# Relative-position bias lines written by one transfer per head group, with a mirrored bias grid

## The edit

The first and second grid axes run from positive to negative differences. Keys and queries are then read forwards by both phases, the row tiles go through the queries' halves in the other order of names, and the layer's output, which comes out in the queries' mirrored order, is mirrored as ScalarE copies it out of PSUM. With the mirrored table the window moves forwards with x, so one transfer for each group names all 32 windows as overlapping runs: 32 x 252 runs of 32 floats. SyncE issues both, one behind the other, and then the bias loads of both groups; ScalarE issues none.

```diff
-        lines_stored = sem("lines_stored")
-        late_lines_stored = sem("late_lines_stored")
+        lines_stored = [sem(f"lines_stored_{g}") for g in range(G)]
...
-            return r, h, (NHALF - 1 - r) * (NT // NHALF) + t
+            return r, h, r * (NT // NHALF) + t
...
-        def lines_out(eng, g, x, done):
-            src = table_dram.ap().rearrange("h (a w) -> h a w", w=DX)[g * HG:(g + 1) * HG, :, W - 1 - x:2 * W - 1 - x]
-            eng.dma_start(lines_dram.ap()[g, x], src).then_inc(done, 16)
...
-                    sp.dma_start(q_stack[KS + part:KS + part + 1, g, NHALF - 1 - r].bitcast(F32)
+                    sp.dma_start(q_stack[KS + part:KS + part + 1, g, r].bitcast(F32)
...
-                                     lines_dram.ap()[g, :, h, ROWS - 1 - yl:ROWS - 1 - yl + NA]
+                                     lines_dram.ap()[g, :, h, yl:yl + NA]
...
-            for x in range(0, W, 2):
-                lines_out(sp, 0, x, lines_stored)
-            sp.wait_ge(lines_stored, 16 * W)
-            bias_in(0)
-            for x in range(W):
-                lines_out(sp, 1, x, late_lines_stored)
-            sp.wait_ge(late_lines_stored, 16 * W)
-            bias_in(1)
+            for g in range(G):
+                src = bass.AP(tensor=table_dram.ap().tensor, offset=g * HG * DY * DX,
+                              ap=[[1, W], [DX, HG * DY], [1, W]])
+                sp.dma_start(lines_dram.ap()[g].rearrange("x h a w -> x (h a) w"), src).then_inc(lines_stored[g], 16)
+            for g in range(G):
+                sp.wait_ge(lines_stored[g], 16)
+                bias_in(g)
...
-                pe.matmul(psum[:, bank, :], lhsT, back(keys, 0, HALF, N), start=True, stop=True)
-                pe.matmul(psum[:, bank + 1, :], lhsT, back(keys, HALF, HALF, N), start=True,
+                pe.matmul(psum[:, bank, :], lhsT, keys[:, 0:HALF], start=True, stop=True)
+                pe.matmul(psum[:, bank + 1, :], lhsT, keys[:, HALF:N], start=True,
...
-                                               q_stack[:, g, NHALF - 1 - half, 2 * j + i, ::-1],
+                                               q_stack[:, g, half, 2 * j + i, :],
...
-                nc.scalar.copy(o[:, g, half * HALF:(half + 1) * HALF],
-                               psum[:, 4 + half, :]).then_inc(SEMS["o_ready"], 1)
+                nc.scalar.copy(back(o[:, g, :], half * HALF, HALF, N), psum[:, 4 + half, :]).then_inc(SEMS["o_ready"], 1)
...
-            act.wait_ge(table_stored, 32)
-            for x in range(1, W, 2):
-                lines_out(nc.scalar, 0, x, lines_stored)
...
-                        a0 = (H - ROWS - ROWS * t) * W
+                        a0 = ROWS * t * W
...
-                        a0 = (half * (H // NHALF) - ROWS * t + H - ROWS) * W
+                        a0 = (half * (H // NHALF) + ROWS * t) * W
...
-    d = np.arange(1 - side, side, dtype=np.float32)
+    d = np.arange(side - 1, -side, -1, dtype=np.float32)
```

## What the kernel has to compute

```python
def layer0(x, gamma, w_qkv, w_out, cpb):
    xn = (x - mean(x, axis=1)) / sqrt(var(x, axis=1) + 1e-5) * gamma
    q, k, v = split(einsum('oc,bcn->bon', w_qkv, xn), 3)       # 8 heads of 32, n = 1024
    sim = einsum('bhdi,bhdj->bhij', q, k) * 32 ** -0.5
    rel = grid[:, None, :] - grid[None, :, :]                  # 1024 x 1024 pairs of pixels
    rel = sign(rel) * log(abs(rel) + 1)
    bias = mlp(rel)                                            # 2 -> 64 -> 64 -> 8 heads, leaky
    out = einsum('bhij,bhdj->bhdi', softmax(sim + bias[None]), v)
    return einsum('oc,bcn->bon', w_out, out) + x

def layer1(x, Wf, bf, Wg, bg, Wh, bh, gamma):
    attn = softmax((Wf x + bf)^T (Wg x + bg), axis=2)
    return gamma * ((Wh x + bh) attn) + x

out = layer1(layer0(x))
```

## Where the time went without the edit

| what | value |
|---|---|
| time, median of 3 runs | 1791.99 us (1791.25 to 1793.11) |
| the profiled execution's own time | 1792.51 us |
| its span | 1790.7 us |
| TensorE matmul busy | 1590.5 us, 89% |
| VectorE busy | 1478.0 us, 83% |
| ScalarE busy | 1382.0 us, 77% |
| chain that ended last | PE 49%, DVE 24%, issue 18%, SPq 3%, ACT 3%, DMA 2% |
| granted TensorE clock, mean | 0.936 |

### One profiled run, no edit

One profiled execution on the slowest core, in us unless ns is written; L12 is line 12 of the kernel. 1 busy time (PEld: TensorE's weight loads), 2 busy tenths in 40 slices (PEclk: granted clock), 3 DMA queues, 4 the chain that ended last, 5 costly groups with the idle time before them and its releaser, 6 DMA issues.

```text
span 1790.7 us, 18676 instructions
## 1 busy us (share of the span) xinstructions
PE 1590.5 (89%) x5976; PEld 754.6 (42%) x5976; DVE 1478.0 (83%) x2168; ACT 1382.0 (77%) x2033; POOL 7.1 (0%) x5
## 2 busy tenths in 40 slices
PE   6268899899998999889998999989998999989988
PEld 2033334345353444435453443535444453535424
DVE  3157988898988988898888989898888989899853
ACT  2066889778887878878787888888798788889743
POOL 1000000000000000000000000000000000000000
PEclk8577869999999999999999999999999999999999
DMA  3972204320350203501152203502034102500100
GB/s 87 221 173 69 59 1 130 95 59 1 89 157 4 59 1 107 141 24 36 46 159 45 59 1 107 142 1 60 25 117 108 51 10 80 141 4 0 37 12 23
DMA packets 58121, 122.71 MB, mean 69 GB/s; under 512 B 22292, under 2 KB 23828, under 8 KB 58024
## 3 DMA queue, kind: packets, MB, share of 16 engines
q1 hardware_dynamic: 50952, 114.85, 23.3%
q10 hardware_dynamic: 7072, 6.68, 1.5%
HBM read 78.92 MB, written 44.13 MB: 69 GB/s over the span
## 4 chain that ended last, share of the span: by engine, by line
PE 49%; DVE 24%; issue 18%; SPq 3%; ACT 3%; DMA 2%; ACTq 1%; DVEq 0%
DVE biased L1015 13%; PE psum L533 9%; PE psum L608 9%; PE psum L635 8%; PE psum L587 5%; DVE biased L1029 5%; PE psum L413 5%; PE psum L588 4%; PE psum L456 3%; SPq L330 2%; PE psum L490 2%; PE psum L466 1%; ACT biased L829 1%; DMA xn<-in_x_dram 1%; ACT probs L846 1%
## 5 line engine op out<-in xcount | busy, mean ns | idle before, releaser
L1015 DVE CUSTOM_DVE_ANT_0 biased<-psum,bias_lines_sb 128x1024 f32<-128x1024 f32 x512 | 617.3, 1222 | 157.5 <-PE psum L588 150.1
L829 ACT ACTIVATE biased<-biased,nmax 128x1024 f32<-128x1024 f32 x512 | 587.2, 1147 | 140.5 <-DVE nmax L1015 136.1
L846 ACT ACTIVATE probs<-biased 128x1024 f32<-128x1024 f32 x512 | 536.5, 1056 | 127.9 <-DVE biased L1029 107.5
L1029 DVE TENSOR_TENSOR biased<-psum,bias_lines_sb 128x1024 f32<-128x1024 f32 x512 | 598.0, 1220 | 44.7 <-PE psum L608 34.2
L608 PE MATMUL psum<-q_stack,k_stack 98*128 98x512 f32 x1024 | 393.5, 492 | 39.3 <-DVE nmax L1015 16.2
L587 PE MATMUL psum<-k_stack,q_stack 96*128 96x512 f32 x512 | 330.2, 645 | 92.7 <-DVE nmax L1015 48.5
L608 PEld LDWEIGHTS psum<-q_stack,k_stack 98*128 98x128 f32 x1024 | 179.0, 201 | 328.2 <-issue 152.5
L635 PE MATMUL psum<-probs,vT 128*32 128x512 f32 x2048 | 283.5, 623 | 6.1 <-DVE st L896 3.9
L587 PEld LDWEIGHTS psum<-k_stack,q_stack 96*128 96x128 f32 x512 | 99.9, 195 | 277.1 <-DVE nmax L1015 176.4
L588 PE MATMUL psum<-k_stack,q_stack 96*128 96x512 f32 x512 | 211.8, 414 | 0.0
L533 PE MATMUL psum<-probs 128*128 128x512 f32 x384 | 186.6, 592 | 0.0
(11 more groups left out here) (78 smaller groups left out, 1091.0 us busy)
## 6 DMA issues: line engine op xcount, KB each, us to landing
q_stack<-q_parts SPq DMA_DIRECT2D x90, 256.0 KB, 5.5
k_stack<-k_parts SPq DMA_DIRECT2D x45, 512.0 KB, 7.4
q_parts<-st SPq DMA_DIRECT2D x15, 1024.0 KB, 3.9
k_parts<-st SPq DMA_DIRECT2D x15, 1024.0 KB, 4.2
xn<-in_x_dram SPq DMA_DIRECT2D x8, 1024.0 KB, 8.9
x<-in_x_dram SPq DMA_DIRECT2D x8, 1024.0 KB, 9.5
out_dram<-x SPq DMA_DIRECT2D x8, 1024.0 KB, 4.1
bias_lines_sb<-bias_lines SPq DMA_DIRECT2D x32, 240.0 KB, 8.0
```

The lines of the kernel that those rows point to most:

```text
L829: nc.scalar.activation(biased[:, m % BIASED, :], biased[:, m % BIASED, :], ACT.Exp, scale=-1.0, bias=nmax[:, m:m + 1], accum_out=rowsum[:, ...
L846: nc.scalar.activation(probs[:, n % P_SLOTS], biased[:, n % BIASED, :] .rearrange("p (i n) -> p i n", i=2), ACT.Exp).then_inc(SEMS["probs_ ...
L1015: nc.vector.tensor_tensor_reduce(biased[:, m % BIASED, :], pair(bank_of(g, first, ("rows", m))), bias_lines[:, g * HG + h, a0:a0 + N], -1. ...
L1029: nc.vector.tensor_tensor(biased[:, n % BIASED, :].rearrange("p (i n) -> p i n", i=2), psum[:, bank:bank + 2, :], bias_lines[:, g * HG + 2 ...
```

## Expected

Body paced by TensorE and VectorE, first 137 us bound by transfers. Mean product at 81 + 37 = 118 against 136, gain 18 us, less 1 for clock and collisions: 17 us, 1775 us, 1766 to 1785 in 8 of 10 cases.

## Timing with the edit

Run time stayed within half a per cent, down by 0.33%.

The kernel takes 1787.02 us, median of 7 runs (1783.07 to 1790.26), against 1792.07 us before (median of 7); the ratio is 0.9967, with a 95% interval from 0.9955 to 0.9979. It is 5.05 us faster, where 17 were forecast.

What follows compares the result with a forecast made beforehand.

Steps and rivals of the forecast that it cites:

- the price of the collision: Before the first row product: stores meet both groups' early bias loads, so about 5 of ScalarE's 6 us are kept.
- for the clock and for new collisions: Whole kernel: 1 us taken off the 18 us gain for a low clock in the beginning and new collisions.
- The first half of the sum: Start to first row product: ScalarE some 6 us earlier, about 5 us kept, product at 81 us against 86.38.
- The second half: First row product to next image's mean product: some 37 us, 28 to the image's issue and 9.13 to land.
- everything later moves with the mean product: After the next image's mean product: all later work comes earlier with it, a gain of 18 us.
- reading order costs nothing: Body: nothing expected; TensorE's reversed reads already at natural pace, ScalarE's mirrored write 1012 ns against 1004.
- The way to a slower kernel: Start: one transfer of 8,064 128-byte pieces takes some 40 us per group, VectorE starts late, about 1805 us; slower 0.04.

## Looking back

### Why the prediction was wrong

**Main cause.** The change frees two issuing engines, and gives most of it back as contention: with the lines out of the way, SyncE issues the bias loads of both head groups, 32 transfers of 240 KB, by 60.5 us, straight into the time in which the first group's q and k are fetched on ScalarE's queue. There they took 53.5% of the transfer engines' time and left 44.0%, and the q load on which the first product of the attention waits took 28.51 us, with the product at 97.12 us. What met it were in the main the second group's loads, the last in SyncE's queue. With the second group's bias loads held back until that q has landed, and nothing else altered, the load took 12.23 us, the product came at 81.86 us and the kernel took 1770.03 us instead of 1787.02.

**The step that failed** is the price of the collision between the first group's transfers and the bias loads of both groups: ScalarE was to be some 6 us earlier, and the first row product was to keep about 5 of these and come at 81 us. The collision was seen and named, but only for the stores of k and q, at about 1 us, with 1 us more off the total for the clock and for new collisions. The k store took 6.56 us, as before; the q store took 14.38 us against 10.8; the load of q, which wasn't priced at all, took 28.51 us where the kernel before had 12.2 at most, and the product came at 97.12 us. The bytes were there to be counted. Between the first bias load's issue and that product, 39 to 97 us, 14.1 MB moved: the bias loads (32 x 240 KB, 7.9 MB), the loads of k and q (3.1 MB), their stores (2.1 MB) and the second line transfer (1.0 MB). At the 220 GB/s that the kernel before moved from 45 to 90 us, that is 64 us of transfers by estimate, where the forecast left 42.

**The first half of the sum was off twice.** ScalarE was forecast to be some 6 us earlier. It cast k 10.8 us earlier and its k store was issued 9.0 us earlier, 1.8 of these from an earlier start of that execution. The q store then took 3.6 us longer than before, where about 1 was priced, so that the q load was issued 5.6 us earlier, at 66.09 us against 71.67. That this is near the 5 us of the forecast is luck: two misses offset each other.

**The second half held.** From the first row product to the next image's mean product, TensorE's first work on that image, 37 us were forecast, and 34.2 passed, against 49.9 before, since SyncE was free when group 1's q came: 25.7 to the image's issue, with 28 forecast, and 8.5 to land, with 9.1. That is 15.7 us gained; the later first product, by 10.7 us, takes most of it, and 5.0 us are left at the mean product. That the medians, too, are 5.05 us apart is partly chance: in the two profiled executions the start makes up 1.8 of the 5.0 us, and they are 2.2 us apart at the end (1792.51 and 1790.26).

With the second group's bias held back the same stretch took 34.4 us, and the two products came at 81.86 and 116.29 us, near the 81 and 118 of the forecast. So the path was right and the price of sharing the transfer engines wrong: the forecast fits a kernel in which one group's bias loads come early, not both. That everything later moves with the mean product, as was assumed, is so only roughly. With the second group's bias held back it led by 20.0 us, and the profiled execution ended 20.4 us earlier than that before (23.3 between the medians, 1770.03 against 1793.34); with that group's line transfer held back too it led by 13.6 us, and the execution ended 18.4 us earlier. No run here shows where the difference comes from.

**That reading order costs nothing was right.** With the mirrored grid, forward reads and mirrored copy, but the old transfers, the kernel took 1793.3 us against 1793.34, ratio 0.9999 (0.9988 to 1.001), so it costs nothing beyond some 2 us either way. ScalarE's mirrored copy took 566 ns, as the plain one did.

**The way to a slower kernel was put in the wrong place.** It was to be one slow transfer of 128-byte pieces, some 40 us for each group. That transfer was quick: the first group's lines were out 8.4 us after SyncE's first issue (30.96 to 39.35), where 32 transfers needed 14.9 (32.73 to 47.62). The second group's line transfer was cheap too: held back along with that group's bias loads, it gave the first row product 1.3 us, or 3.1 us counted from the k store's issue. It was the early end of the lines that made the harm, as it brought the bulk loads forward.

The Trainium skill, on the page "DMA: Bandwidth & Descriptors" in its section "Queues, rings and completion order", says that each transfer engine goes round robin between the queues that have work for it, a packet at a time. The trace agrees: while both queues had work, from 66 to 90 us, the profile counts 690 packets on SyncE's and 687 on ScalarE's. Even turns were not even shares: SyncE's packets were larger (3.54 MB in all against 1.96), and its queue had 65.3% of the engines' time to 37.2%. The queue whose data was urgent got no preference. In the kernel before, from 71 to 87 us, the counts were not equal (3249 of SyncE's 128-byte pieces to 1266), so one to one holds here for the bulk loads only.

### What to carry to other kernels

When a change makes an issuing engine free, list what it will issue next and whose transfers that will meet; count those bytes over the rate of that stretch before the gain is taken. Loads that aren't needed for a long time belong behind the one load that the compute engines wait for, by a wait on its semaphore: here that one wait was worth 17 us, over three times what the change had gained without it. And look for a gap for the bulk load: with the second group's line transfer held back too, its bias loads came later and met the next urgent store, which went from 4.5 to 12.38 us. The next mean product came 6.4 us later for it, though the two times, 1772.12 and 1770.03 us, lie too close together for these runs to separate.

### What the runs showed of the hardware

- One transfer of 32 x 252 overlapping runs of 128 bytes landed in 8.4 us from its issue, while 32 transfers of a thirty-second each, on two queues, took 14.9 us; on SyncE each of those cost 0.73 us of issuing (the median of 48; the second group's 32 took 43.93 us in all beside other transfers), and each bias load of 240 KB 0.42 us (median).
- Two queues with bulk loads took turns by packets, and the queue with the larger packets got more of the engines: from 82 to 90 us 267 packets and 1.38 MB had 74.4% of their time, 264 packets and 0.48 MB had 28.1%. The slowest of the six 256 KB loads of q took 28.5 us beside bias loads, and 12.2 us without them.
- TensorE reads its moving operand backwards at the pace of forward reading: 1,024 column products took 492 ns each before and 490 after, and with the 1,024 row products, which changed direction as well, TensorE was busy 1590.5 us before and 1589.6 after.
